# Moving work between engines in a selective scan, and two routing blocks in another order

**Profiler page.** How to read it: one execution, slowest core, us unless ns; L and a number is a source line. 1 busy time by engine, 2 the same in 40 slices (tenths; PEclk the granted TensorE clock), 3 DMA queues, 4 the chain that set the end, 5 groups by cost and what they waited for, 6 DMA issues and landing times. The chain is left out here.

```text
span 4053.6 us, 51692 instructions
## 1 busy us (share of the span) xinstructions
PE 3772.0 (93%) x17986; PEld 2220.6 (55%) x17986; DVE 2806.8 (69%) x3519; ACT 2340.7 (58%) x3659; POOL 1873.0 (46%) x1133
## 2 busy tenths in 40 slices
PE   9999999999999976789999899999999988869998
PEld 7887444444444342247888644444444435448886
DVE  4334877777777368945888877777777644668888
ACT  2224677777777735423777626666666641537775
POOL 1001687787877718920000147888888830000001
PEclk9999999999999987889999979999999999979999
DMA  9997566666666512022888767777777640328887
GB/s 355 327 339 247 136 155 153 159 152 156 152 156 152 127 60 83 0 97 85 323 317 322 285 176 173 172 168 174 176 175 172 133 113 32 84 90 323 322 320 264
DMA packets 298957, 750.50 MB, mean 185 GB/s; under 512 B 56878, under 2 KB 90414, under 8 KB 264906
## 3 DMA queue, kind: packets, MB, share of 16 engines
q1 hardware_dynamic: 249306, 569.44, 41.7%
q0 software_dynamic: 49392, 177.76, 21.9%
HBM read 475.44 MB, written 98.96 MB: 142 GB/s over the span
## 5 line engine op out<-in xcount | busy, mean ns | idle before, releaser
L1026 ACT ACTIVATE prob<-psum 128x512 f32<-128x512 f32 x1628 | 918.0, 598 | 402.4 <-PE psum L902 373.1
L1222 POOL TENSOR_TENSOR den_pool<-den_pool,prob 128x1024 f32<-128x1024 f32 x405 | 1018.7, 2515 | 87.4 <-DVE den_pool L1127 33.2
L902 PE MATMUL psum<-q_stack,k_ring 98*128 98x512 f32 x2048 | 961.3, 500 | 20.5 <-ACT prob L1026 16.8
L1098 DVE CUSTOM_DVE_ANT_0 psum<-psum,mask_q 128x1024 f32<-128x1024 f32 x512 | 627.0, 1234 | 229.2 <-PE psum L864 213.4
L1094 DVE TENSOR_REDUCE row_max<-psum 128x1 f32<-128x1024 f32 x512 | 609.9, 1219 | 225.1 <-PE psum L864 219.5
L902 PEld LDWEIGHTS psum<-q_stack,k_ring 98*128 98x128 f32 x2048 | 395.7, 194 | 526.0 <-ACT psum L1032 199.2
L864 PE MATMUL psum<-k_ring,q_stack 96*128 96x512 f32 x2048 | 670.2, 409 | 12.0 <-DMA q_stack<-prob 5.2
L1982 DVE TENSOR_TENSOR weight_lo<-weight_raw,weight_hi 128x2048 fp32r<-128x2048 f32 x180 | 411.1, 2290 | 113.8 <-ACT weight_hi L1978 113.5
L913 PE MATMUL psum<-prob,x 128*32 128x512 f32 x3256 | 474.7, 608 | 3.2 <-ACT prob L1026 0.8
L864 PEld LDWEIGHTS psum<-k_ring,q_stack 96*128 96x128 f32 x2048 | 389.7, 194 | 97.8 <-issue 18.0
L2157 POOL DMA_DIRECT2D y_slots<-xnT x28 | 15.3, 548 | 860.0 <-ACT xnT L2261 860.0
(11 more groups left out here) (468 smaller groups left out, 6582.7 us busy)
## 6 DMA issues: line engine op xcount, KB each, us to landing
den_dma<-prob POOLq DMA_DIRECT2D x211, 512.0 KB, 5.1
k_ring<-k_hi SPq DMA_DIRECT2D x1024, 64.0 KB, 2.3
weight_raw<-in_L_ffn_Wu SPq DMA_DIRECT2D x60, 1024.0 KB, 7.3
weight_raw<-in_L_ffn_Wd SPq DMA_DIRECT2D x60, 1024.0 KB, 5.5
weight_raw<-in_L_ffn_w SPq DMA_DIRECT2D x60, 1024.0 KB, 6.6
den_dma<-xnT POOLq DMA_DIRECT2D x72, 512.0 KB, 5.0
k_ring<-k_lo SPq DMA_DIRECT2D x512, 64.0 KB, 2.6
w_o<-in_L_ffn_w SPq DMA_DIRECT2D x30, 1024.0 KB, 7.3
```

What stands on the lines that cost most here:

```text
L902: e.matmul(out, k_ring[:, n % kring, kt * P:(kt + 1) * P], q_stack[h % n_q][:], start=not masked, stop=True, skip_group_check=masked and b ...
L1026: e.activation(prob[b // 2 % n_p][:, b % 2, :], bank_of("block", b), ACT.Exp, scale=scale).then_inc(s_exp, 1)
L1098: e.tensor_tensor_reduce(out=max_banks(q), in0=max_banks(q), in1=masks[0][:, i, 2 * c2 * KC:2 * (c2 + 1) * KC], scale=1.0, scalar=-3.0e38, ...
L1222: e.tensor_tensor(den[:], den[:], tile, ALU.add).then_inc(s_dpool, 1)
```

**Old kernel.**

| | us |
|---|---|
| median of 3 runs | 4054.88 |
| lowest and highest | 4051.78, 4061.97 |
| the profiled execution | 4055.3 |
| its span | 4053.6 |
| scan's first to last VectorE instruction | 1536.30 to 1744.40 |
| output projection, TensorE's first product | 1750.20 |
| second layer's routing block | 3564.2 to 3612.6 |
| first up product of its experts | 3628.31 |

**Reference program.**

```python
def selective_scan(u, delta, A, Bm, Cm, D):          # 512 tokens, 1024 channels, 16 states
    dA = jnp.exp(delta[..., None] * A)
    dBu = delta[..., None] * Bm[:, :, None, :] * u[..., None]
    def step(h, xs):
        dA_t, dBu_t, C_t = xs
        h = dA_t * h + dBu_t
        return (h, jnp.einsum('bdn,bn->bd', h, C_t))
    ...                                              # lax.scan over the tokens
    return y + u * D
y = selective_scan(u, delta, A, Bm, Cm, D) * silu(z)
x = residual + y @ out_proj_w                        # then layernorm, 2 of 8 experts, a shared expert
```

```python
o = attention(x) @ w_o
h = layernorm(x + o, g1, b1)
probs = softmax(h @ wg)                              # 8 experts
topv, topi = top_k(probs, 2)                         # weights renormalized
...                                                  # h1 = gelu(h w1 + bb1), y = h1 w2 + bb2 of each expert
return layernorm(h + moe, g2, b2)
```

**Patch.** In the scan, states are taken in pairs. The even one of a pair has its input from GpSimd (two wide products a group instead of four), and GpSimd multiplies it with C. The odd one has its input from TensorE: delta u is turned in tiles of 128 tokens (L1717) and multiplied from the right with a diagonal matrix that holds B of those tokens (L1728), which gives delta u B in PSUM; its decay lies in SBUF, its product with C is VectorE's (L1668) into a tile of its own. The diagonals are built by VectorE ahead of the loop. TensorE's two sums (L1740, L1745) follow the pairs at a distance, and three banks are shared by turns and odd states.

TensorE's and VectorE's loops, as a diff:

```diff
+                def take_turned(m):
+                    e.wait_ge(s_turn, m + 1)
+                    e.activation(du_turned[m % 2][:].rearrange("p t n -> p (t n)"), turn_bank(m), ACT.Copy
+                                 ).then_inc(s_turned, 1)
...
+                    if j == NST - 5 and m + 1 < GT:
+                        take_turned(m + 1)
...
+                    if m == 0:
+                        e.wait_ge(s_bmm, 1)
+                        e.tensor_copy(b_cols[:].rearrange("p t n -> p (t n)"), k.bank(7)[:, 0:TT * half]).then_inc(s_bcols, 1)
+                        e.wait_ge(s_bcols, 1)
+                    for t in range(TT):
+                        e.tensor_scalar(b_diag[:, m, t, :], k.ident[:], b_cols[:, t, m:m + 1], None, ALU.mult
+                                        ).then_inc(s_bdiag, 1)
...
+                    if n % 2:
+                        e.wait_ge(s_dbpe, n // 2 + 1)
+                        inp = h(n // 2)
+                    else:
+                        if n // 2 < NH or n // 2 % NH == 0:
+                            e.wait_ge(s_db, db_done(n // 2))
+                        inp = db_of(n // 2)
+                    e.tensor_tensor_scan(out=inp, data0=da(n), data1=inp, initial=0.0, op0=ALU.mult, op1=ALU.add
                                          ).then_inc(s_h, 1)
-                    if n > 0 and n - 1 in by_dve:
-                        c_states(n - 1)
-                    m, st = divmod(n, NST)
-                    if st == 9 and m > 0:
+                    if n % 2 == 0 and n > 0:
+                        c_states(n // 2 - 1)
...
+                def turn(m):
+                    if m == 0:
+                        e.wait_ge(s_du, 1)
+                    else:
+                        e.wait_ge(s_pdu, m)
+                    wait_for_bank(e, ("turn", m))
+                    for t in range(TT):
+                        cols = slice(t * P, (t + 1) * P)
+                        ins = e.transpose(turn_bank(m)[:, cols], du[:, m, cols], k.ident[:])
+                    ins.then_inc(s_turn, 1)
+
+                def inputs(q):
+                    m, n = divmod(q, half)
...
+                    wait_for_bank(e, ("state", q))
+                    for t in range(TT):
+                        ins = e.matmul(h(q)[:, t * P:(t + 1) * P], du_turned[m % 2][:, t, :], b_diag[:, n, t, :],
+                                       start=True, stop=True)
+                    ins.then_inc(s_dbpe, 1)
+
+                def sum_dve(q):
+                    m, n = divmod(q, half)
+                    if n == 0:
+                        if m >= 2:
+                            e.wait_ge(s_z, m - 1)
+                        e.wait_ge(s_diag, m + 1)
+                        e.matmul(y(m), d_diag[:, m, :], u[:, m, :], start=True, stop=False)
+                    e.wait_ge(s_cd, q + 1)
+                    e.matmul(y(m), k.ident[:], ch[q % n_h][:], start=False, stop=False).then_inc(s_sumd, 1)
+
+                def sum_pool(p):
+                    m, n = divmod(p, half)
+                    e.wait_ge(s_cp, p + 1)
+                    e.matmul(y(m), k.ident[:], db_of(p), start=False, stop=n == half - 1).then_inc(s_sump, 1)
...
+                for at in range(-TURN_LEAD, pairs + POOL_LAG):
+                    if (at + TURN_LEAD) % half == 0 and at + TURN_LEAD < pairs:
+                        turn((at + TURN_LEAD) // half)
+                    if 0 <= at + MM_LEAD < pairs:
+                        inputs(at + MM_LEAD)
+                    if 0 <= at - DVE_LAG < pairs:
+                        sum_dve(at - DVE_LAG)
+                    if 0 <= at - POOL_LAG:
+                        sum_pool(at - POOL_LAG)
```

GpSimd issues its wide product one step ahead, then the steps of the next group, then four products with C. SyncE fetches both halves of the output projection's weights in the scan's block:

```diff
+                for dst, done, at, g in ((b_all, s_b, 0, 0), (c_all, s_c, NST, 2), (c_all, s_c, NST, 0), (b_all, s_b, 0, 1),
+                                         (c_all, s_c, NST, 3), (c_all, s_c, NST, 1)):
...
                 e.dma_start(k.xnT[:], out_w[:, 0:DT, :]).then_inc(s_half, 16)
+                e.dma_start(w_rest, out_w[:, DT:, :]).then_inc(s_half, 16)
```

The output projection stands in the experts' block. Its four tiles come first there, VectorE adds each tile and takes its statistics at once, and the first two weight splits of the shared expert stand ahead of that:

```diff
+                e.wait_ge(s_half, 32)
+                for i in range(TT):
+                    tokens = slice(i * P, (i + 1) * P)
+                    matmuls(e, k.bank(2 + i), [(zs[:, c, tokens], k.xnT[:, c, :]) for c in range(DT)] +
+                            [(zs[:, c, tokens], xn[:, c - DT, :]) for c in range(DT, GT)]).then_inc(s_out, 1)
...
+                ex.dve_first_split(e)
+                for i in range(TT):
+                    e.wait_ge(s_out, i + 1)
+                    e.tensor_tensor(k.x[:, i, :], k.x[:, i, :], k.bank(2 + i), ALU.add).then_inc(s_x, 1)
+                    e.wait_ge(s_x, i + 1)
+                    norm.dve_stats(e, k.x, i)
+                norm.dve_gather(e)
```

The count of places takes 8 products instead of 14:

```diff
-            terms = [(self.k.ones[:], both[:, j, :]) for j in range(i)]
-            if i < TT:
-                terms.append((self.tri[:], both[:, i, :]))
-            ins = matmuls(p, self.k.bank(7)[:, (TT + i) * E:(TT + i + 1) * E], terms)
-        ins.then_inc(self.s_count, 1)
+        place = self.counted()[:, 0:TT, :]
+        matmuls(p, self.counted()[:, TT, :], [(self.k.ones[:], both[:, j, :]) for j in range(TT)])
+        for j in range(1, TT):
+            p.matmul(place[:, j:, :], self.k.ones[:], both[:, 0:TT - j, :], start=j == 1, stop=False, skip_group_check=True)
+        p.matmul(place, self.tri[:], both[:], start=False, stop=True, skip_group_check=True).then_inc(self.s_count, 1)
```

In the second layer's routing block each token tile goes through statistics, rows, turn and logits by itself; the picks, the gather of the first rows and the loads and splits of the first two weight chunks move from the sparse experts' block into this one, and b2 is added by GpSimd:

```diff
+                    e.wait_ge(s_small, 7 * 16)
+                    for m in range(TT):
+                        e.tensor_tensor(k.x[:, m, :], k.x[:, m, :], gains[2], ALU.add).then_inc(s_xb, 1)
                     e.wait_ge(norm.s_rows, TT)
...
+                    for m in range(TT):
+                        norm.pe_turn_tile(e, hh, m)
+                        e.wait_ge(norm.s_xT, m + 1)
+                        route.pe_logits_tile(e, m)
                     route.pe_count(e)
+                    slots.pe_first_by_tile(e)
...
+                    for m in range(TT):
+                        e.wait_ge(norm.s_rows, m + 1)
+                        rows.act_tile(e, m)
+                        norm.act_turned_tile(e, k.xnT, m)
                     route.act(e)
+                    for q in range(weights.split):
+                        weights.act(e, q)
+                    for c in range(DT):
+                        slots.act(e, 0, c)
...
+                        e.wait_ge(s_o, m + 1)
+                        norm.dve_tile(e, xn, gains[0], m)
+                        if m > 0:
+                            norm.dve_tile_rows(e, hh, xn, gains[1], m - 1)
+                    norm.dve_tile_rows(e, hh, xn, gains[1], TT - 1)
                     rows.dve(e)
+                    route.dve_select(e)
+                    weights.dve(e, 0)
+                    route.dve_slots(e)
+                    slots.dve_in(e, 0)
+                    e.wait_ge(slots.s_no, 1)
                     for m in range(TT):
-                        e.tensor_tensor(k.x[:, m, :], k.x[:, m, :], gains[2], ALU.add).then_inc(s_xb, 1)
-                    route.dve_select(e)
-                    route.dve_slots(e)
+                        slots.dve_pick(e, 0, m)
+                    weights.dve(e, 1)
+                    route.dve_spill(e)
+                    for c in range(DT):
+                        slots.dve(e, 0, c)
```

565 lines of the change are left out of this document (306 added, 259 removed).

**Outcome.** New time over old: 0.9924, so faster.

The changed kernel takes 4023.69 us (median of 3, 4022.9 to 4029.77) against 4054.88: a ratio of 0.9924, 95% interval 0.9911 to 0.9937. A second set of 5 on another occasion gave 4024.03 and 0.9916 (0.9902 to 0.9929). The profiled execution's span fell from 4053.6 to 4022.0 us. 4025 was forecast.

What follows compares the result with a forecast made beforehand. The prediction took VectorE and GpSimd to bound the scan, and chains of waits the output projection and second routing. Its terms, -12.5 - 10.9 - 7.9 = -31.3 on 4055.3, gave 4024; it forecast 4025 us, range 4010 to 4044.

Steps and rivals of the forecast that it cites:

- The scan, steady part: Scan loop: VectorE gives up 4 C products of 0.59 us per group, 25.64 to 23.28 us, gaining 18.9 over 8 groups.
- Its ends: Scan's start and tail: +2.45 us for added TensorE instructions and ScalarE's copy, +2.5 for sums behind the last product.
- The 1.4 for a slow start of the loop: Scan's first group: +1.4 us, as TensorE still runs at the lower clock there and is itself the bound.
- the 12.5 of the forecast: Whole scan: -18.9 + 2.45 + 2.5 + 1.4 = -12.5 us, between -15 and +4.
- The output projection: Weights fetched early and no lower clock save 7.3 us, statistics beside TensorE 1.9; with the count -10.9 together.
- The count's 0.15 us a product: Shared expert: count of places drops from 28 instructions to 16 in both layers, about 0.15 us each, saving 1.7.
- The second routing: Second layer's routing, tile by tile: first up product at 3620.4 against 3628.31, -7.9 us, bounds -10 and 0.
- What I left at nothing: Cross attentions and experts' steady state unchanged, and the stall at the start of the second layer's units as before: 0.
- The second one: Rival in the scan: TensorE runs at or near the lower clock; about 4199 us at a steady 0.50, chance 0.06.
- The first rival: Scan: TensorE becomes the bound, at pitch 0.16 a group takes 25.3 us and the whole 4040; chance 0.18.
- The third: Rival: second layer's routing chain stays as long and the third chunk holds up the third unit longer; 4032, chance 0.12.
- The fourth: Rival: late weights mean VectorE's statistics and splits finish no earlier, and the scan is at its bound; 4050, chance 0.05.

Runs made afterwards that it cites:

- pe_more: Changed kernel with two of a pair's four input products issued twice on TensorE, 4 more instructions per pair of states; 4045.09 us.
- sum_small: Changed kernel with TensorE's sums of GpSimd's states cut to 128 of 512 columns; 4025.07 us.
- w_rest_late: Changed kernel with the second half of the output projection's weights fetched in the experts' block again instead of the scan's; 4024.43 us.
- load_four: Changed kernel with the third and fourth weight chunks also loaded in the second layer's routing block; 4019.86 us.
- split_early: routing_best with the first weight chunk split in the gaps of the tile chain and the third split in the routing block; 4016.24 us.
- copy_early: Changed kernel with ScalarE's first-tile split and copy ahead of the fourth root, table load behind the second copy, in the second routing; 4017.11 us.
- routing_best: Changed kernel with the edits of copy_early and load_four, and TensorE turning tile m+1 ahead of tile m's logits; 4014.62 us.
- after_again: The changed kernel unedited, run once more beside the next runs on the same chip; 4024.03 us, ratio 0.9916 to the kernel before.
- scan_only: The kernel before with the new scan alone, keeping its old output projection, count and routing; 4042.25 us, ratio 0.9963.

**Why the prediction was right.**

**The scan, steady part.** Right in mechanism, and nearly in size: 4 products at 0.59 are 2.36 a group, and 2.45 was measured, 25.64 to 23.19. The first group won more, 22.0 instead of 25.6. pe_more and sum_small show VectorE as the bound, with TensorE 0.6 us a group behind. The pitch taken from the linear attention's row (0.1175) was 0.11 here.

**Its ends.** The tail is as worked out (+2.6 for +2.5), and sum_small moved it by three shorter sums. The start was mis-sized in the profiled execution (+4.9 for +2.45) by TensorE's clock, not by the instructions that I counted; with the clock as it was before, +2.8. The 1.4 for a slow start of the loop was paid: in the profiled execution the clock was 0.50 again from 1557.95 to 1561.36 and the second group took 24.35 us instead of 23.19, so that the first scan and the last product with C are 185.81 apart; in w_rest_late, load_four and split_early, without that fall, they are 184.5 apart. The table's -19.7 is thus -21.0 and 1.3, for -18.9 and 1.4. From the copy of dbc to the last gate, the scan's whole term was 12.2 us in the profiled execution and 15.9 in w_rest_late, by the clock alone; that it met the 12.5 of the forecast so closely is luck.

**The output projection.** 7.7 and 2.2 for 7.3 and 1.9; w_rest_late puts 7.2 of it back. The count's 0.15 us a product was taken from no row; the stretch won 1.6 where 1.7 was forecast. The weight splits did not hold up the last add: the second ends at 1744.20, the add starts at 1760.25.

**The second routing.** From the last add, rows complete after 4.2 us (4.7 forecast), last logits end after 17.0 (17.8), picks from 29.0 (30.2), first up product 41.05 (42.2). The tile chain ran at the lower clock as assumed. Part of its length I had put on TensorE's pace, and it is ScalarE's order: the first copy stood behind the fourth root and a table load, which copy_early took away.

**What I left at nothing.** The stall at the start of the second layer's units was not "as it was": in the eight profiles with two chunks the third unit came 0.9 to 2.4 us later than before and the clock fell behind it, and in their mean the stage took 429 us instead of 425 to 427 (three with the chunks of load_four took 425.3 to 425.5, routing_best 426.6). In the profiled execution 0.95 of the 3.3 given back stand at the fourth unit. The rest comes behind a second pause, 350 us later, of 2.31 us where the kernel before has 1.31, and a second fall of the clock. That pause recurs in after_again and in routing_best (2.36 and 2.42) and in no other profile; its cause is not shown. The first layer's sparse experts gained 2.5 that nobody had counted. 1.0 of it lies in the first unit, whose clock was 0.76 over its first 7 us where it had been 0.57, and recurs in all profiles but scan_only and w_rest_late; the other 1.5 does not recur (418.88 us for the stage in after_again, 416.62 here). These two, and the late start, nearly cancel with what the terms won beyond their sizes. That the total is off by only 1.3 us, where executions of the changed kernel range from 4018.65 to 4030.74, is luck.

**The rivals.** The second one's mechanism exists (0.73 in sum_small), but works the other way here: the change filled TensorE and its clock went from 0.90 to 1.00. The rule weighed there, from the Trainium skill's "TensorE: Matmul & The Clock Gate", section "A second HAM failure mode: psum-queue depth-cycling", is that a cycle through PSUM banks, with short pauses between the groups of products, makes the clock go to and fro. This scan does not show it with TensorE 97% busy (1.00 from 1600 to 1700 us); sum_small, with the same cycle at 82%, does (0.95). The first rival missed by 0.6 us a group. The third was wrong on the chain of tiles (first up product 41.05 us after the last add, 50.09 before) and right on the third chunk. The fourth did not come: the last add is 7.7 us nearer to the gate.

**What to carry to other kernels.**

When two engines bound a loop and a third has time, count what the third one gets to the instruction: here it ended 3% short of becoming the bound itself, and in pe_more 32 instructions more a group cost 18.4 us where the scan's edit had won 12.2. When a transfer or a split is moved into an earlier block, look at the next one in the ring, which then comes late; and look at the order on the engine that copies between two others before blaming the pace of either.
